# Rewriting the three lists that order a vision block's steps on all engines

### Which function is being tuned?

```python
h = patches @ W.T + b + pos
n = layernorm(layernorm(h)) * ln_w + ln_b
z, xBC, dt = split(n @ in_proj_w)                  # 384, 384 + 64 + 64, 6 heads
x, B, C = split(silu(causal_conv1d(xBC, 4 taps)))
dt = softplus(dt + dt_bias)
y = selective_scan(x, dt, -exp(A_log), B, C) + x * D
y = rmsnorm(y * silu(z)) * rms_w
a = (y @ out_proj_w) * sigmoid(n @ gate_w + gate_b)
h = h + layernorm(h) + a @ out_w + out_b
f = layernorm(h)
c = top-2 of sigmoid(f @ router_w + routing_bias), normalised   # 3 routed experts
out = h + shared(f) + sum_e c_e * expert_e(f)      # each: (silu(f @ g) * (f @ u)) @ d
...
```

### Which lines change?

The three lists are written anew. The steps in them are the same, each once per group; only their order differs. So every engine issues the same instructions on the same operands, in another order, and the units get other mixer banks of the three. The steady list whole, and the start of the first list:

```diff
 ORDER = """
-    xt0 comb0 comb1 embed0 embed1 comb2 cb0 norm1 f0 cb1 xt1 store h0 f1 xn1 comb3 xt2 xt3 comb4 comb5 h1 comb6
-    g0 f2 g1 comb7 h2 w0 f3 h3 ta tb w1 cb2 f4 w2 cb3 split d00 dt soft0 w3 h4 cb4 y0 soft1 comb8 f5 x0 x1 w4
-    cb5 conv0 soft2 w5 soft3 h5 s0 f6 soft4 z0 comb9 h6 soft5 y1 comb10 d01 soft6 f7 y2 s1 x2 s2 conv1 soft7 h7
-    soft8 soft9 f8 soft10 sz0 d10 oa gate ob h8 soft11 glow silu0 f9 ss z1 soft12 h9 conv2 ow0 ow1 d11 norm2 f10
-    ga h10 f11 gb xn2 soft13 h11 d20 silu1 cum f12 z2 d21 t2a keep t2b cpart d30 silu2 bc sz1 sz2 base route
-    conv3 d31 silu3
+    comb0 comb1 embed0 comb2 embed1 comb3 norm1 f0 cb0 g1 cb1 h0 f1 comb4 xn1 xt0 g0 h1 w0 xt1 f2 xt2 comb5 h2
+    comb6 w1 cb2 comb7 f3 xt3 ta w2 split h3 tb f4 y0 cb3 h4 f5 dt soft0 w3 cb4 soft1 h5 cb5 w4 f6 x0 w5 comb8
+    soft2 x1 s0 d00 conv0 y1 y2 comb9 h6 soft3 comb10 f7 s1 d01 s2 soft4 store z0 x2 conv1 h7 soft5 silu0
+    soft6 sz0 soft7 f8 d10 ob h8 soft8 soft9 oa gate soft10 glow f9 d11 h9 ss conv2 ow0 ow1 f10 norm2 ga
+    soft11 z1 h10 f11 soft12 gb xn2 soft13 silu1 h11 f12 d20 cum z2 sz1 d21 t2a keep silu2 t2b bc sz2 base d30
+    cpart conv3 route d31 silu3
 """.split()
...
 PROLOGUE = """
-    piece0@0 piece1@0 wproj@0 piece2@0 embed0@0 embed1@0 norm1@0 piece3@0 xn1@0 bias@0 ta@0 tb@0 wout@0 piece4@0
-    piece5@0 dt@0 piece6@0 split@1 soft0@0 soft1@0 x0@0 soft2@0 piece7@0 z0@0 soft3@0 x1@0 x2@0 conv0@0 piece8@0
...
+    wproj@0 piece0@0 embed0@0 embed1@0 piece1@0 piece2@0 norm1@0 bias@0 xn1@0 piece3@0 piece4@0 wout@0 ta@0
+    tb@0 dt@0 piece5@0 soft0@0 soft1@0 piece6@0 soft2@0 split@1 x0@0 soft3@0 piece7@0 ga@0 soft4@0 z0@0 x1@0
...
```

More of the change, by code:

```diff
@@ L119 @@
 PROLOGUE = """
-    piece0@0 piece1@0 wproj@0 piece2@0 embed0@0 embed1@0 norm1@0 piece3@0 xn1@0 bias@0 ta@0 tb@0 wout@0 piece4@0
-    piece5@0 dt@0 piece6@0 split@1 soft0@0 soft1@0 x0@0 soft2@0 piece7@0 z0@0 soft3@0 x1@0 x2@0 conv0@0 piece8@0
-    soft4@0 soft5@0 soft6@0 base@0 soft7@0 sz0@0 bc@0 soft8@0 conv1@0 soft9@0 conv2@0 silu0@0 ga@0 conv3@0
-    soft10@0 silu1@0 soft11@0 silu2@0 soft12@0 embed0@1 embed1@1 piece9@0 piece10@0 soft13@0 gb@0 norm1@1
-    split@2 silu3@0 z1@0 cum@0 z2@0 xn1@1 xt0@0 g0@0 g1@0 xt1@0 xt2@0 cpart@0 xt3@0 sz1@0 ta@1 tb@1 cb0@0 w0@0
@@ L125 @@
[L125 to L134, removed]
@@ L135 @@
-    soft12@2 keep@1 norm2@1 f10@0 h10@0 z2@2 f11@0 xn2@1 soft13@2 f12@0 h11@0 d20@0 cum@2 ga@2 d21@0 t2a@1 t2b@1
-    d30@0 gb@2 cpart@2 silu2@2 sz1@2 route@1 base@2 d31@0 conv3@2 sz2@2 silu3@2
+    wproj@0 piece0@0 embed0@0 embed1@0 piece1@0 piece2@0 norm1@0 bias@0 xn1@0 piece3@0 piece4@0 wout@0 ta@0
+    tb@0 dt@0 piece5@0 soft0@0 soft1@0 piece6@0 soft2@0 split@1 x0@0 soft3@0 piece7@0 ga@0 soft4@0 z0@0 x1@0
+    gb@0 soft5@0 piece8@0 x2@0 soft6@0 soft7@0 conv0@0 base@0 bc@0 conv1@0 soft8@0 piece9@0 conv2@0 soft9@0
@@ new lines @@
+    silu0@0 soft10@0 embed0@1 conv3@0 sz0@0 soft11@0 z1@0 silu1@0 soft12@0 silu2@0 silu3@0 embed1@1 piece10@0
+    norm1@1 soft13@0 xt0@0 z2@0 g1@0 xn1@1 cum@0 xt1@0 cpart@0 xt2@0 xt3@0 split@2 g0@0 w0@0 cb0@0 ta@1 tb@1
+    w1@0 cb1@0 cb2@0 sz1@0 w2@0 sz2@0 dt@1 cb4@0 y0@0 soft0@1 soft1@1 cb3@0 soft2@1 w3@0 s0@0 w4@0 cb5@0 w5@0
+    x0@1 soft3@1 soft4@1 soft5@1 y1@0 y2@0 s1@0 soft6@1 x1@1 s2@0 z0@1 soft7@1 x2@1 conv0@1 oa@0 ob@0 z1@1
+    conv1@1 gate@0 conv2@1 bc@1 ss@0 soft8@1 ga@1 glow@0 silu0@1 silu1@1 ow0@0 soft9@1 soft10@1 ow1@0 base@1
@@ new lines @@
+    soft11@1 soft12@1 silu2@1 z2@1 gb@1 soft13@1 conv3@1 norm2@0 embed0@2 xn2@0 embed1@2 xt0@1 norm1@2 t2a@0
+    t2b@0 xn1@2 xt2@1 cum@1 silu3@1 f0@0 sz0@1 route@0 h0@0 cpart@1 comb0@0 f1@0 g0@1 g1@1 cb0@1 sz1@1 cb1@1
+    xt3@1 h1@0 comb1@0 xt1@1 comb2@0 w0@1 comb3@0 f2@0 cb2@1 w1@1 h2@0 ta@2 comb4@0 tb@2 f3@0 cb3@1 h3@0
+    comb5@0 w2@1 f4@0 cb4@1 x0@2 w3@1 y0@1 x1@2 w4@1 h4@0 x2@2 comb6@0 cb5@1 conv0@2 conv1@2 w5@1 dt@2 f5@0
+    comb7@0 soft0@2 h5@0 s0@1 y1@1 f6@0 s1@1 y2@1 soft1@2 h6@0 d00@0 soft2@2 soft3@2 sz2@1 f7@0 s2@1 d01@0
@@ L137 @@
+    soft4@2 comb8@0 split@3 h7@0 f8@0 gate@1 comb9@0 glow@1 comb10@0 ob@1 oa@1 bc@2 soft5@2 d10@0 h8@0 f9@0
+    h9@0 soft6@2 d11@0 soft7@2 soft8@2 z0@2 ss@1 conv2@2 ow0@1 soft9@2 sz0@2 keep@0 store@0 soft10@2 f10@0
+    ow1@1 z2@2 soft11@2 norm2@1 z1@2 soft12@2 h10@0 f11@0 soft13@2 xn2@1 h11@0 d20@0 sz1@2 cum@2 f12@0 ga@2
+    d21@0 t2a@1 silu0@2 t2b@1 base@2 silu1@2 sz2@2 cpart@2 d30@0 silu2@2 keep@1 gb@2 route@1 d31@0 conv3@2
+    silu3@2
 """.split()
 EPILOGUE = """
-    f0@6 cb0@7 xt0@7 h0@6 f1@6 g0@7 g1@7 h1@6 w0@7 xt1@7 comb0@6 f2@6 xt2@7 h2@6 w1@7 cb1@7 f3@6 xt3@7 cb2@7
@@ L140 @@
[L140 to L144, removed]
@@ L145 @@
-    comb7@7 comb8@7 f8@7 comb9@7 h8@7 comb10@7 d10@7 store@7 f9@7 h9@7 d11@7 f10@7 d20@7 h10@7 f11@7 h11@7 d21@7
-    d30@7 f12@7 d31@7
+    comb0@6 f0@6 cb0@7 xt0@7 h0@6 f1@6 g0@7 h1@6 xt1@7 xt2@7 f2@6 g1@7 h2@6 comb1@6 w0@7 cb1@7 f3@6 w1@7 xt3@7
+    h3@6 comb2@6 cb2@7 f4@6 w2@7 y0@7 h4@6 comb3@6 cb3@7 w3@7 cb4@7 w4@7 store@6 comb4@6 d00@6 keep@7 cb5@7
+    w5@7 s0@7 f5@6 y1@7 y2@7 s1@7 h5@6 s2@7 f6@6 h6@6 f7@6 d01@6 comb5@6 comb6@6 oa@7 h7@6 ob@7 gate@7 comb7@6
+    comb8@6 glow@7 f8@6 ss@7 h8@6 comb9@6 comb10@6 ow0@7 ow1@7 d10@6 norm2@7 f9@6 h9@6 f10@6 d11@6 store@7
@@ L147 @@
+    xn2@7 h10@6 f11@6 d20@6 t2a@7 t2b@7 h11@6 f12@6 d21@6 f0@7 h0@7 f1@7 route@7 comb0@7 h1@7 comb1@7 f2@7
+    comb2@7 h2@7 d30@6 comb3@7 f3@7 d31@6 h3@7 comb4@7 f4@7 h4@7 comb5@7 f5@7 h5@7 d00@7 f6@7 comb6@7 h6@7
+    comb7@7 f7@7 h7@7 comb8@7 d01@7 comb9@7 comb10@7 f8@7 h8@7 d10@7 f9@7 h9@7 f10@7 d11@7 h10@7 f11@7 h11@7
+    d20@7 d21@7 d30@7 d31@7 f12@7
 """.split()
```

### Where does the old version spend its time?

One profiled execution on the slowest core, in us unless ns is written; L12 is line 12 of the kernel. 1 busy time (PEld: TensorE's weight loads), 2 busy tenths in 40 slices (PEclk: granted clock), 3 DMA queues, 4 the chain that ended last, 5 costly groups with the idle time before them and its releaser, 6 DMA issues.

```text
span 617.6 us, 12615 instructions; the slowest of 8 cores (614.8 to 617.6 us)
## 1 busy us (share of the span) xinstructions
PE 517.6 (84%) x4437; PEld 366.5 (59%) x4437; DVE 523.4 (85%) x1249; ACT 360.0 (58%) x909; POOL 319.0 (52%) x348
## 2 busy tenths in 40 slices
PE   1947396899868988999799978998899989898895
PEld 1825264756547645765477646855576657566564
DVE  3789979869998998899979998899889997987663
ACT  2246476368635874757655874677575856673431
POOL 8565614433763486256843584437824482474342
PEclk9768569879989998999989998999999999999999
DMA  8553020000001200030001200020001000100000
GB/s 230 183 169 105 1 79 0 21 2 1 2 1 35 84 1 2 2 118 2 2 1 40 80 1 2 21 99 2 1 2 40 1 3 1 40 2 1 30 11 23
DMA packets 9735, 22.22 MB, mean 36 GB/s; under 512 B 1382, under 2 KB 4582, under 8 KB 9672
## 3 DMA queue, kind: packets, MB, share of 16 engines
q1 hardware_dynamic: 9672, 21.41, 11.3%
HBM read 16.59 MB, written 2.41 MB: 31 GB/s over the span
## 4 chain that ended last, share of the span: by engine, by line
DVE 45%; PE 26%; issue 12%; ACT 7%; POOL 6%; DMA 2%; SPq 0%; DVEq 0%; ACTq 0%; POOLq 0%
DVE conv L1009 8%; DVE fh L1222 3%; DVE ft L1213 3%; DVE cs L1036 3%; PE down L1561 3%; DVE wgt L1070 2%; DVE sp L968 2%; PE down L1563 2%; PE down L1562 2%; DMA zt<-in_w 2%; POOL y L554 2%; DVE stats L897 2%; DVE xdt L1058 2%; PE mix L1501 2%; PE mix L1503 2%
## 5 line engine op out<-in xcount | busy, mean ns | idle before, releaser
L762 ACT ACTIVATE ft<-gate 128x392 f32<-128x392 f32 x96 | 47.5, 495 | 72.6 <-PE gate L1543 71.1
L573 POOL TENSOR_TENSOR fh_lo<-fh,fh_hi 128x384 f16<-128x384 f32 x96 | 89.3, 930 | 0.0
L1009 DVE SCALAR_TENSOR_TENSOR conv<-xpad,cols,conv 128x392 f32<-128x392 f32 x96 | 76.3, 795 | 3.4 <-ACT conv L647 1.0
L571 POOL TENSOR_TENSOR resth_lo<-fh,resth_hi 128x8 f16<-128x8 f32 x96 | 29.0, 302 | 93.9 <-ACT fh_hi L770 93.5
L1561 PE MATMUL down<-down_hi,fh_hi 128*128 128x192 f16 x288 | 71.2, 247 | 6.5 <-DVE acc L1236 3.5
L1213 DVE SCALAR_TENSOR_TENSOR ft<-ft,gate 128x392 f32<-128x392 f32 x96 | 53.4, 556 | 23.3 <-ACT ft L762 23.0
L1563 PE MATMUL down<-down_hi,fh_lo 128*128 128x192 f16 x288 | 71.0, 246 | 0.0
L1562 PE MATMUL down<-down_lo,fh_hi 128*128 128x192 f16 x288 | 71.0, 246 | 0.0
L739 ACT ACTIVATE decay<-mix,ncum 98x196 f32<-98x196 f32 x96 | 40.9, 426 | 26.8 <-PE mix L1435 25.1
L1222 DVE TENSOR_TENSOR fh<-ft,up 128x392 f32<-128x392 f32 x96 | 53.2, 554 | 0.8
L770 ACT ACTIVATE fh_hi<-fh 128x384 f16<-128x384 f32 x96 | 49.1, 512 | 0.0
(11 more groups left out here) (298 smaller groups left out, 1842.8 us busy)
## 6 DMA issues: line engine op xcount, KB each, us to landing
patches<-in_patches SPq DMA_DIRECT2D x16, 588.0 KB, 6.2
out<-acc SPq DMA_DIRECT2D x8, 288.0 KB, 2.2
ft<-in_experts_gate SPq DMA_DIRECT2D x2, 384.0 KB, 4.6
fh<-in_experts_up SPq DMA_DIRECT2D x2, 384.0 KB, 3.8
acc<-h SPq DMA_DIRECT2D x8, 73.5 KB
conv<-in_tok_w SPq DMA_DIRECT2D x1, 576.0 KB, 5.3
y<-in_out_weights SPq DMA_DIRECT2D x1, 576.0 KB, 12.7
zb<-in_w SPq DMA_DIRECT2D x1, 547.0 KB, 10.4
```

The costliest lines, as they stand in the source:

```text
L573: gp.tensor_tensor(fh_lo[:, e % 2, k, :], fh[:, (t - 1) % 2, 0:MAIN], fh_hi[:, e % 2, k, :], ALU.subtract).then_inc(flo_ready.sem, 1)
L762: A(ft[:, t % 2, :], gate_ps[t % 2][:, 0:T], ACT.Tanh, scale=0.5).then_inc(ft_ready.sem, 1)
L1009: ins = V.scalar_tensor_tensor(out, xpad[:, k, :, tap:tap + TOKENS], col["conv_w"][:, TAPS * k + tap:TAPS * k + tap + 1], out, ALU.mult, A ...
```

### How long did it take before?

| | |
|---|---|
| time, median of 3 runs | 619.37 us (619.13 to 623.4) |
| profiled execution, its own time | 619.53 us |
| its span on the slowest core | 617.6 us (cores: 614.8 to 617.6) |
| TensorE matmul busy | 517.6 us, 84% |
| VectorE busy | 523.4 us, 85% |
| ScalarE busy | 360.0 us, 58% |
| GpSimd busy | 319.0 us, 52% |
| chain that ended last | VectorE 45%, TensorE 26%, issue 12%, ScalarE 7%, GpSimd 6%, DMA 2% |

### What was predicted before the run?

The prediction took nearly full VectorE and TensorE as the bound. A net 1 us a turn over five steady turns gave 619.4 - 5 = 614 us, with the start even and the end's perhaps 1 us left out; range 603 to 625.

### Faster or slower?

Run time went down by 7.4%.

| | before | after |
|---|---|---|
| time, median of 4 runs | 620.61 us | 575.71 us |
| ratio of times, 95% interval | | 0.926 (0.922 to 0.930) |
| profiled execution, its own time | 619.53 us | 575.95 us |
| its span on the slowest core | 617.6 us | 574.0 us |
| VectorE busy | 523.4 us, 85% | 492.0 us, 86% |

One of the four runs of after (609.16 us) had one die at a lower clock than the other and is left out of the ratio; the range of the other three is 573.04 to 575.95 us. The new lists make the kernel 7.4% faster, about 45 us, nine times what was forecast.

What follows compares the result with a forecast made beforehand.

Steps and rivals of the forecast that it cites:

- VectorE and TensorE are both nearly full: Steady turns: in 60 us VectorE is busy 53.1 us and TensorE 55.1 us, while ScalarE and GpSimd have room.
- reordering removes no busy time and can win idle gaps only: Whole change: busy time stays, so only idle gaps on VectorE and TensorE can be won.
- the waits for `ss` and the output rows, 2.3 us, would close: Around the scan's end: VectorE's waits of 1.35 us for squares' sums and 0.91 us for output rows should mostly close.
- the projection `z1` no longer stands ahead of them: Steady turn: taking `z1` out from between `ss` and `ow0` should help close VectorE's 0.91 us wait for output rows.
- a net gain of 1 us a turn remains: Steady turns: closed gaps of 2.3 us against some 1 us of new wait; net 1 us a turn, 5 us over five.
- VectorE's total idle time: Steady turn of 67.6 us: VectorE idles in about 7.7 us of it.
- the patch split between `ta` and `tb` costs 1 us a turn: Steady turn, ScalarE: the patch split between them may make VectorE wait some 1 us for `tb`.
- the start is even: Start: `wout` on VectorE fills time while first transposes are made but delays the projections behind; taken as even.
- The fear: Start, part of the 629 us slower case: `wout` delays first projections by some 5 us; slower by over 1%, chance 0.21.
- the end gives about 1 us, by `d20` behind `f11`: End of the kernel: moving `d20` behind `f11` gives perhaps 1 us, within the error of the rest.

### Why was the prediction wrong?

The main cause of the outcome, as far as two traces can tell: the new steady list shortened a full steady turn from 67.6 to 60.5 us, by closing waits of VectorE and TensorE (VectorE's idle time fell by 4.4 us a turn) and by making the same VectorE instructions shorter (its busy time fell by 2.7 us a turn, as they spent less time held behind GpSimd's). Of these 7.1 us, 1.65 us are TensorE's clock: the same turn of the kernel before takes 67.63 us on a core whose clock falls to the lower level in it and 65.98 us on one whose clock does not. Between the sums of squares of groups 1 and 6 the kernel gained 31.8 of the 43.6 us between the profiled spans. Which of the many moves inside the list brought how much was not tested by a run.

- **That VectorE and TensorE are both nearly full** in the steady turns and set the turn was right: after the change they are busy for 58.0 and 58.7 of 60.5 us, and nothing else became the limit.
- **That reordering removes no busy time and can win idle gaps only** was wrong, and is one of the two steps that decided the miss. VectorE's busy time fell from 523.4 to 492.0 us with the same 1249 instructions. What was read as busy was in part time in which an instruction was held behind one of GpSimd's: the instructions that took over 0.4 us longer than their fastest instance lost 100.1 us before and 67.0 us after. In one turn `cs` fell from 2.07 to 0.56 us, the six series steps of the softplus from 3.0 to 1.6 us in all, and one step of the routing weights from 1.16 to 0.16 us; a few others became longer (the last routing step to 1.04 us, the twelve convolution taps by 0.7 us in all), 2.7 us net. The trace of before has the sign of it: in the turn from 242 us a softplus step of 24 elements a row lasts 1.31 us, beside steps of the same shape with 0.17 us.
- **That the waits for `ss` and the output rows, 2.3 us, would close** came true in number: both are gone. The reasons hold in part. For `ss`, `d11` and `h9` now fill the wait, but GpSimd's last sum ahead of it also went from 2.06 to 1.06 us. For the output rows, the reason given was that the projection `z1` no longer stands ahead of them; yet in the kernel before, with `z1` in place, VectorE waits under 0.05 us for them in a turn at full clock and 0.9 to 1.1 us where the clock is low. That wait was the clock's. And only VectorE's side was priced. TensorE waited 1.64 us there, after which its granted clock was 0.58 over 4 us, so that the output rows took 3.4 us instead of 2.0. In the turn after, the wait is 0.33 us and the clock stays at 1.00.
- **That a net gain of 1 us a turn remains** was the other: the term measured 7.1 us in the turn looked at, and 6.4 us on average over five. TensorE's clock, 1.65 us of it, had no term at all. Waits outside the place that was looked at closed too: the softplus step's from 1.1 to 0.1 us a turn, the expert accumulation's by 0.5 us, the transposes' by 0.4 us; VectorE's total idle time, named as 7.7 us in the prediction and then set aside, fell from 6.9 to 2.5 us. TensorE waited 1.4 to 1.8 us a turn at each of four places, of which `ss` is one; after the change it waits under 0.5 us at each.
- **That the patch split between `ta` and `tb` costs 1 us a turn** was too high: VectorE's wait for `tb` came, but amounts to 3.6 us in the whole kernel and 0.2 us in the turn looked at.
- **That the start is even** was wrong. Up to the sums of squares of group 1 the kernel gained 8.5 us. The fear was that the split of the output weights, now ahead of the first transposes, delays the projections by 5 us. It took 11.3 us before because GpSimd was busy beside it, and takes 2.9 us in its new place, where GpSimd is idle. In the same stretch `cs` of group 0 took 6.65 us before, beside three GpSimd instructions, and 0.56 after. Together these are 14.5 us less on VectorE, of which other held instructions took some back.
- **That the end gives about 1 us, by `d20` behind `f11`,** was too low: it gave 3.3 us behind the sums of squares of group 6, and how much of that is `d20` is not known.

The sum was thus built from one place of the turn, and everything outside it was assumed to stay as it was.

### What carries over to other kernels?

When a whole order changes and two in-order engines are at 90%, take the total idle time of the turn as what a better order may win, not just the gaps that a look at the new list explains. Divide each small instruction's duration by its fastest instance: where the same 24-element step takes 0.17 us in one place and 1.3 us in another, and ends with a GpSimd instruction, the excess is contention and may be won by putting that step where the other engine is idle. A TensorE gap ahead of a run of matmuls may be followed by a lower clock, so count the matmuls behind it too. Cores that run the same program do not all get the lower clock in the same turn, and their difference in that turn is its price.

### What did the runs show of the hardware?

- VectorE instructions that run beside GpSimd's can last as long as what GpSimd still has to do: `cs` (64 x 392) took 0.56 us alone and 6.65 us where GpSimd went through three instructions in a row, without VectorE getting in between. VectorE's instruction and its neighbours on GpSimd, before:

```profile
69.99 6.65 DVE L1036 SCALAR_TENSOR_TENSOR cs<-convt,conv 64x392 f32<-64x392 f32 x1
```

```profile
69.64 1.84 POOL L519 TENSOR_TENSOR roots<-roots_in,power 98x8 f32<-98x8 f32 x1 [1.19 <-DVE roots_in L919]
71.45 4.77 POOL L514 TENSOR_TENSOR pat_lo<-patches,pat_hi 128x1176 f16<-128x1176 f32 x2
```

- The lower clock set in about 1.3 us behind the start of `ss` in the row of 308.86 us and lasted until about 313.5 us, although TensorE had no idle time in it. The same wait of 1.65 us at 240.98 us on core 0 was followed by no lower clock. A turn with it took 67.63 us and one without it 65.98 us.
